# A two-layer decoder on one core: prologue for three attention jobs, other load order, and tail steps in halves

### Which function is being tuned?

```python
# layer 0
a = softmax(q k^T / sqrt(128)) v        # self attention, 16 heads of 8
x1 = layernorm(x + a)
x2 = layernorm(x1 + cross_attention(x1, ctx) )   # 16 heads of 8, with biases and Wo
x3 = layernorm(x2 + moe(x2) + bias)     # 8 experts, top 2, capacity 256, gelu
# layer 1
x4 = layernorm(x3 + windowed_top32_attention(x3))  # window 64, 8 heads of 16, decoder matmul
x5 = layernorm(x4 + softmax(x4 ctx^T) ctx)         # plain attention
out = layernorm(x5 + quantised_ffn(x5)) # 8-bit steps: one maximum over all of x5,
                                        # and one over the whole hidden activation
```

### What does the change do?

The first three jobs' projections, and the first two jobs' values, move from the stages into a prologue on each engine. Job 0 writes its scores to four banks in place of two. On the sync queue the second part of the weights, x by rows and the context move in among the first spreads, and the large loads (layer 1's weights, zeroes for y, two experts' weights, the context by rows) move behind the last spread. Within the stages layernorm steps, max turns and routing stand in another order; the last job's low parts of the probabilities are shared between POOL and VectorE. In the tail the last batch's kept weights, turns, contexts and decoder matmuls go in halves, its result moves from POOL to VectorE, the second half of layer 1's keys is made later, the maximum of x5 is taken in halves, the second bias goes to POOL, and one more all-partition maximum of a constant (`wake`) is made at the start while the other one moves ahead of x5's layernorm.

```diff
-        ROUTED_AT = {B // 2 + 1: (0,), B // 2 + 2: (1, 2), B // 2 + 3: (3,)}
+        ROUTED_EARLY = {B // 2 + 2: 1, B // 2 + 3: 2}
+        ROUTED_LATE = {B // 2 + 1: 0, B // 2 + 3: 3}
...
+        def max_bank(job, j):
+
+            return bank[j] if job.i == 0 else bank[j % 2]
...
-            sp.dma_start(x_all[:], x_rows.rearrange("b t d -> t b d")).then_inc(S("x_loaded"), 16)
-            sp.dma_start(wa[:, COLS_A["wq2"][0]:WIDTH_A], pack_a[:, COLS_A["wq2"][0]:WIDTH_A]).then_inc(S("wa2_loaded"), 16)
-            sp.dma_start(cT_all[:], ctx_cols.rearrange("b d c -> d b c")).then_inc(S("cT_loaded"), 16)
...
-            sp.wait_ge(S("pads_ready"), 2)
-            for i in range(3):
+            def pads(i):
                 for what in ("q", "k"):
                     sp.dma_start(spread_dram[what][i][:, PARTS], pad_row[what][:]).then_inc(S("pads_ready"), 16)
-            spread(JOBS[0])
-            spread(JOBS[1])
-            for what in ("q", "k"):
-                at = COLS_A[f"b{what}2"][0]
-                for gi in range(G):
-                    sp.dma_start(bias_col[what][32 * gi:32 * gi + 32, :],
-                                 pack_a[:, at + gi:at + gi + 1].rearrange("(j r) c -> j r c", r=32)[:, 0:HD, :],
-                                 allow_slow_non_contiguous=True).then_inc(S("bias_loaded"), 16)
-            spread(JOBS[2])
-            spread(JOBS[3])
-            sp.dma_start(wb[:], pack_b).then_inc(S("wb_loaded"), 16)
-            spread(JOBS[4])
-            sp.dma_start(c_all[:], ctx_rows.rearrange("b c d -> c b d")).then_inc(S("c_loaded"), 16)
-            sp.wait_ge(S("pool_consts"), 17)
-            for h in (0, 1):
+
+            def zero_y(h):
+                if h == 0:
+                    sp.wait_ge(S("pool_consts"), 17)
                 sp.dma_start(y_dram[h * TOK:(h + 1) * TOK, :].rearrange("(p r) d -> p (r d)", p=P),
                              zeros[:]).then_inc(S("y_zeroed"), 16)
-            spread(JOBS[5])
-            for p in (0, 1):
-                sp.dma_start(w1_in[p][:], w1[p]).then_inc(S(f"w1_loaded{p}"), 16)
-                sp.dma_start(w2_in[p][:], w2[p]).then_inc(S(f"w2_loaded{p}"), 16)
-            spread(JOBS[6])
-            spread(JOBS[7])
+
+            def load_biases():
+                for what in ("q", "k"):
+                    at = COLS_A[f"b{what}2"][0]
+                    for gi in range(G):
+                        sp.dma_start(bias_col[what][32 * gi:32 * gi + 32, :],
+                                     pack_a[:, at + gi:at + gi + 1].rearrange("(j r) c -> j r c", r=32)[:, 0:HD, :],
+                                     allow_slow_non_contiguous=True).then_inc(S("bias_loaded"), 16)
+
+            def load_expert(e):
+                p = e % 2
+                sp.dma_start(w1_in[p][:], w1[e]).then_inc(S(f"w1_loaded{p}"), 16)
+                sp.dma_start(w2_in[p][:], w2[e]).then_inc(S(f"w2_loaded{p}"), 16)
+
+            sp.wait_ge(S("pads_ready"), 2)
+            pads(0)
+            spread(JOBS[0])
+            pads(1)
+            sp.dma_start(wa[:, COLS_A["wq2"][0]:WIDTH_A], pack_a[:, COLS_A["wq2"][0]:WIDTH_A]).then_inc(S("wa2_loaded"), 16)
+            spread(JOBS[1])
+            pads(2)
+            sp.dma_start(x_all[:], x_rows.rearrange("b t d -> t b d")).then_inc(S("x_loaded"), 16)
+            spread(JOBS[2])
+            sp.dma_start(cT_all[:], ctx_cols.rearrange("b d c -> d b c")).then_inc(S("cT_loaded"), 16)
+            load_biases()
+            for i in range(3, len(JOBS)):
+                spread(JOBS[i])
+            sp.dma_start(wb[:], pack_b).then_inc(S("wb_loaded"), 16)
+            zero_y(0)
+            zero_y(1)
+            load_expert(0)
+            load_expert(1)
+            sp.dma_start(c_all[:], ctx_rows.rearrange("b c d -> c b d")).then_inc(S("c_loaded"), 16)
...
+            def wake():
+                g.partition_all_reduce(woken[:], tiny[:], P, bass.bass_isa.ReduceOp.max).then_inc(S("a_top_ready0"), 1)
+
+            pool.wait_ge(S("pool_consts"), 6)
+            wake()
...
-                for j in (j0, j0 + 1):
+                for j in (j0, j0 + 1)[:1 if job.i == len(JOBS) - 1 else 2]:
...
-            result(PAIRS - 1, 1)
             power4("x4", halves=(1,))
+            pool.wait_ge(S("a_top_ready0"), 1)
+            wake()
...
+            link(g.tensor_scalar(o_step[1][:], w_step[:, FC:FC + 1], a_step[1][:], None, ALU.mult), 1)
+            link(g.tensor_tensor(b_rec[1][:], o_step[1][:], neg_one[:, 0:1], ALU.pow), 2)
+            link(g.tensor_tensor(b_div[1][:], W("b2f"), b_rec[1][:], ALU.mult), 3)
+            link(g.tensor_scalar(b_int[1][:], b_div[1][:], ROUND, ROUND, ALU.add, ALU.subtract), 4)
+            g.tensor_tensor(b_q[1][:], b_int[1][:], o_step[1][:], ALU.mult).then_inc(S("ff_coef_ready"), 1)
...
-                    if m.i + mp + mj > 0:
+                    if m.i == 0 and mp:
+                        pe.wait_ge(S("max_ready"), mj + 2)
+                    elif m.i:
                         pe.wait_ge(S("max_ready"), m.before(mp) * 4 + mj)
...
+                if u and u.i in ROUTED_EARLY:
+                    route(ROUTED_EARLY[u.i])
...
+            for job in JOBS[0:EARLY]:
+                compact(job, "k")
+                compact(job, "q")
+                if job.i < 2:
+                    project_values(job)
             stages(stage)
...
+            def low_probs(job, p, j):
+
+                dve.wait_ge(S("exp_ready"), job.before(p) * 4 + (j + 1))
+                v.tensor_tensor(p_low[p][j][0:job.K], probs[p][j][0:job.K], p_high[p][j][0:job.K], ALU.subtract
+                                ).then_inc(S("last_probs_ready"), 1)
...
-            dve.wait_ge(S("wa2_loaded"), 16)
-            for what in ("k", "q"):
-                v.tensor_copy(narrow["cross"][what][:].rearrange("d (h r) -> d h r", r=HD),
-                              A(WEIGHT["cross"][what]).rearrange("d (h r) -> d h r", r=32)[:, :, 0:HD]
-                              ).then_inc(S("cross_narrow"), 1)
...
+                    if last_batch and q % 2 == 0:
+                        pe.wait_ge(S("keptT_ready"), b * 2 + 1 + q // 2)
...
-            decode(0)
-            window_context(PAIRS - 1, 1)
+            decode(0, (0, 1, 2, 3), 2)
+            pe.wait_ge(S("score_ready"), 2 * B)
+            decode(1, (0, 1), PAIRS - 1)
+            window_context(PAIRS - 1, 1, last_batch=True)
             turn_x4(0)
             turn_sparse(PAIRS - 1)
-            decode(1)
+            decode(1, (2, 3), PAIRS)
...
-            key_half(1)
...
+                for tiles in ((slice(0, NTILE // 2), slice(NTILE // 2, NTILE)) if last_batch else (slice(0, NTILE),)):
+                    v.scalar_tensor_tensor(kept[p][:, tiles], work[p][:, tiles], 1.5 * MASKED, infl[p][:, tiles],
+                                           ALU.is_le, ALU.mult).then_inc(S("kept_ready"), 1)
...
+            def last_result():
+                dve.wait_ge(S("context_ready"), B)
+                dve.wait_ge(S("heb_out_ready"), B)
+                steps.link(v.tensor_tensor(both[1][:], context[1][:], heb_out[1][:], ALU.add))
+                v.tensor_tensor(sparse[1][:], both[1][:], q_tok[1][:], ALU.mult).then_inc(S("sparse_ready"), 1)
...
+            def x5_max(h):
+                dve.wait_ge(S("x5_ready"), 4 * h + 4)
+                steps.add(v.tensor_reduce(x5_top[:, h:h + 1], four(x5_all, h).rearrange("p b d -> p (b d)"), AX.X, ALU.max))
...
+            last_result()
             decoder_stats(1)
             plain_maxima(0)
             decoder_norm(1)
             plain_maxima(1)
             plain_stats(0)
+            x5_apply(0)
             plain_stats(1)
-            for h in (0, 1):
-                layernorm4_apply("x5", h, lambda b: y5[:, b, :], lambda b: x5_all[:, b, :])
+            x5_max(0)
+            x5_apply(1)
+            x5_max(1)
```

More of the change, by code:

```diff
@@ L432, in spread @@
                                 sp.dma_start(rows, job.parts(of, what)).then_inc(S(f"{what}_stored"), 16)
-                if job.i == 0:
-                    sp.wait_ge(S("pads_ready"), 2 + 16 * 6)
-                else:
+                if job.i < 3:
+                    sp.wait_ge(S("pads_ready"), 2 + 32 * (job.i + 1))
+                if job.i:
                     sp.wait_ge(S("spread"), SPREAD_DMAS * job.i)
@@ L541, in stage @@
                     low_probs(x, 0, 0)
[L542 to L545, removed]
                 if x:
@@ L551, in stage @@
                     add_output_bias(w)
+                if u and u.a == "cross":
+                    power(u)
+                if z and z.a == "self":
+                    power(z)
                 if x:
@@ L616, in _ @@
             fetch_keys(0, 1)
+            pool.wait_ge(S("q_coef_ready"), 2)
             key_half(1)
@@ L695, in _, with link @@
                                        ).then_inc(S(f"a_top_ready{i}"), 1)
+            def link(instruction, i):
+                instruction.then_inc(S("bias_step"), 1)
```

(113 more changed lines are left out.)

56 lines of the change are left out of this document (24 added, 32 removed).

### What did one profiled run look like?

How to read it: one execution, slowest core, us unless ns; L and a number is a source line. 1 busy time by engine, 2 the same in 40 slices (tenths; PEclk the granted TensorE clock), 3 DMA queues, 4 the chain that set the end, 5 groups by cost and what they waited for, 6 DMA issues and landing times.

```text
span 406.2 us, 8552 instructions
## 1 busy us (share of the span) xinstructions
PE 248.4 (61%) x2851; PEld 194.0 (48%) x2851; DVE 277.3 (68%) x1308; ACT 162.4 (40%) x306; POOL 194.5 (48%) x267
## 2 busy tenths in 40 slices
PE   2556677568476526999057749678766953864331
PEld 1334455446355315898024638557655842753001
DVE  1267896777472387511276499999999999347686
ACT  2113465446354203432025636637555561131450
POOL 6005678779497017776134257457545633112002
PEclk9999999999999999999656565666587675555556
DMA  8623255521101102543300000000000000000001
GB/s 241 171 85 92 72 190 194 167 75 31 45 27 29 43 9 63 153 147 117 123 0 1 2 2 2 1 2 2 0 0 0 0 1 0 0 2 1 0 0 52
DMA packets 21491, 21.74 MB, mean 54 GB/s; under 512 B 4687, under 2 KB 16569, under 8 KB 21331
## 3 DMA queue, kind: packets, MB, share of 16 engines
q1 hardware_dynamic: 20435, 19.44, 16.2%
q0 software_dynamic: 1024, 1.89, 1.6%
HBM read 14.64 MB, written 6.90 MB: 53 GB/s over the span
## 4 chain that ended last, share of the span: by engine, by line
DVE 41%; PE 28%; DMA 13%; issue 8%; ACT 5%; POOL 2%; SPq 2%; DVEq 0%; POOLq 0%; ACTq 0%
DVE hT L1757 13%; DVE best L1755 10%; DMA q_dram<-low_q 5%; PE bank L934 4%; DMA qT<-q_dram 3%; DVE max L1442 3%; PE bank L947 3%; PE bank L731 3%; PE bank L770 3%; DMA wa<-pack_a 2%; PE bank L979 2%; SPq L432 1%; PE bank L892 1%; DVE h_max L1866 1%; PE bank L818 1%
## 5 line engine op out<-in xcount | busy, mean ns | idle before, releaser
L1442 DVE TENSOR_REDUCE max<-bank 128x4 bf16<-128x512 f32 (+1 forms) x64 | 34.6, 585 | 19.7 <-PE bank L777 19.5
L528 POOL TENSOR_TENSOR parts_all<-probs_all 128x512 bf16<-128x512 f32 (+1 forms) x32 | 32.6, 1037 | 30.6 <-ACT probs_all L1187 30.1
L1757 DVE MATCH_REPLACE8 hT<-best,hT 128x96 f32<-128x96 f32 x192 | 44.0, 241 | 0.0
L770 PE MATMUL bank<-qT,kT 32*128 32x128 bf16 (+1 forms) x256 | 20.1, 306 | 29.1 <-DVE max L1442 17.7
L528 POOL TENSOR_TENSOR parts_all<-probs_odd 128x512 bf16<-128x512 f32 (+1 forms) x32 | 32.5, 1037 | 9.7 <-ACT probs_odd L1187 9.6
L1755 DVE MAX8 best<-hT 128x8 f32<-128x96 f32 x192 | 33.0, 243 | 0.1
L1042 PE MATMUL bank<-wa,kept 128*96 128x128 f32 x64 | 13.4, 378 | 31.6 <-DVE kept L1767 31.6
L579 POOL TENSOR_TENSOR rstd<-var,neg_half 128x4 f32<-128x4 f32 x8 | 8.2, 1028 | 49.4 <-DVE var L1675 49.4
L770 PEld LDWEIGHTS bank<-qT,kT 32*128 32x128 bf16 (+1 forms) x256 | 12.6, 146 | 35.9 <-issue 29.6
L1187 ACT ACTIVATE probs_odd<-bank 128x512 f32<-128x512 f32 (+1 forms) x32 | 17.3, 590 | 30.2 <-PE bank L770 30.2
L1051 PE MATMUL bank<-vw,hid 96*32 96x17 f32 x512 | 24.3, 216 | 5.5 <-ACT hid L1325 5.5
(11 more groups left out here) (315 smaller groups left out, 769.4 us busy)
## 6 DMA issues: line engine op xcount, KB each, us to landing
w_in<-w SPq DMA_DIRECT2D x16, 256.0 KB, 3.1
qT<-q_dram SPq DMA_DIRECT2D x8, 256.0 KB, 2.7
wb<-pack_b SPq DMA_DIRECT2D x1, 1405.5 KB, 6.0
q_dram<-high_q SPq DMA_DIRECT2D x16, 64.0 KB
kT<-k_dram SPq DMA_DIRECT2D x4, 256.0 KB, 2.9
y_dram<-x3T_all SPq DMA_DIRECT2D x2, 512.0 KB, 5.2
xb_dram<-x_all SPq DMA_DIRECT2D x16, 64.0 KB, 1.6
got_all<-y_dram SPq DMA_DIRECT2D x2, 512.0 KB, 4.3
```

Of the source, the lines that this page charges most:

```text
L528: g.tensor_tensor(p_low[p][j][0:job.K], probs[p][j][0:job.K], p_high[p][j][0:job.K], ALU.subtract).then_inc(S("probs_ready"), 1)
L770: last = mm(bank[2 + j % 2][0:e.K, gi * T:(gi + 1) * T], e.kT(ep)[rows, gi, :], e.qT(ep)[rows, gi, :], start=True, stop=True)
L1442: v.tensor_reduce(maxes[p][:, :, 32 * j + MAXROW], bank[j % 2][:, 0:G * job.K].rearrange("q (g k) -> q g k", g=G), AX.X, ALU.max).then_inc ...
L1757: step = v.match_replace(work[p][:, i, :], best[p][:, r, i, :], src[:, i, :], TAKEN)
```

### What were the times without the change?

| what | value |
|---|---|
| median of three runs | 407.45 us |
| profiled execution, own time / span | 408.39 / 406.2 us |
| busy: DVE / PE / POOL / ACT | 277.3 / 248.4 / 194.5 / 162.4 us |
| chain of waits by engine | DVE 41%, PE 28%, DMA 13%, issue 8%, ACT 5% |
| chain: DMA stores q_dram<-low_q, loads qT<-q_dram | 5.5%, 3.3% |
| last window batch: kept L1767, turned L1042, context L1051, decoder L1083 | 0.97, 1.96, 3.05, 2.09 us, one after the other |
| VectorE's sig L1724, 128x16, beside POOL's k_all L609 | 1.12 us; its neighbour L1723 of the same size 0.17 us |

### What was expected?

It took attention to be bound by a round trip (project, store, load back, score), not by an engine. Terms 4 + 4.5 + 4 + 3.5 + 3.3 = 19.3 us led to 388 us, put at 389, between 382 and 397.

### Did it help?

The kernel now needs 1.2% more time.

The changed kernel takes 410.26 us (median of seven runs, 409.98 to 410.46). The kernel before took 405.13 us (median of seven, 401.87 to 407.74). The ratio is 1.0119, with a 95% interval of 1.0086 to 1.0151, so the change made the kernel slower by about 1.2%, where 389 us was forecast.

What follows compares the result with a forecast made beforehand.

Steps and rivals of the forecast that it cites:

- attention stages that wait for each other and late loads for the experts: Slower case: reordered stages wait in all eight jobs, 2.5 us each, last-placed loads delay experts; near 411 us, chance 0.03.
- The rest nets nothing: All edits not given a term of their own, the second bias on GpSimd among them: no net gain or loss.
- The idle 3.30 us behind x5's maximum are saved: Layer 1's tail: issue taken as first all-partition maximum's set-up; moving it into POOL's idle time saves 3.3 us.
- Large loads last, 4.5 us: Query parts' stores: 3.44 us undisturbed, 4.95 and 6.42 us beside large loads; loads last save 1.5 + 3.0 us.
- Start, 4 us: First jobs: no wait for second weight load, about 2.3 us; four banks, up to 2 us; 4 us in all.
- Drain, 4 us: Attention's end: last projection ahead of one routing, the other earlier, 3 us; last low parts on two engines, 1 us.
- The window batch in halves and the later keys, 3.5 us: Layer 1: last window batch in halves, half the decoder matmuls ahead, 2.5 us; later key half 1 us.

### Why was the prediction wrong?

It said 389 us, between 382 and 397, and faster with a chance of 0.94. The kernel took 410.26 us against 405.13 us. The main cause of the slower time is GpSimd's turn-round: behind an all-partition maximum it started no ordinary operation for 6.9 to 7.7 us, and behind ordinary operations no such maximum for 5.6 to 6.3 us, and two edits of the change put this on the path. With the second bias of the feed-forward layer back on VectorE alone the kernel took 405.64 us, and its tail (from x4's second layernorm power to the end) was 6.1 us shorter than the 60.2 us with the change. With the maximum of a constant back behind x5's powers alone it took 407.78 us, and the tail was 3.9 us shorter. With both back it took 404.06 us, 0.7% less than the kernel before, and the tail was 9.5 us shorter. I had given a slower kernel a chance of 0.03, near 411 us, by attention stages that wait for each other and late loads for the experts. That the time came near 411 us is chance: attention ended 5.8 us sooner in the trace, not later.

**"The rest nets nothing."** This is the step that failed at the greatest cost, 6.1 us. I counted the second bias on GpSimd as neutral, as VectorE is relieved of five operations of 0.15 to 0.21 us. On GpSimd the first of them started 7.66 us behind the all-partition maximum that came before it. The bias was ready at 394.2 us. ScalarE adds it ahead of making the third part of the second matmul's input, and so that matmul started at 396.66 us, 11.6 us behind the reciprocal step of the second maximum, in place of 4.6 us before. The row that could have warned me was in the trace before: GpSimd had been idle for 11.02 us between the maximum and the final power, so nothing there showed that an ordinary operation could start sooner.

**The idle 3.30 us behind x5's maximum are saved.** The forecast took them for the set-up of the first all-partition maximum, which an earlier maximum of a constant would pay in GpSimd's idle time. The reading that a set-up hides in them fits the rows: the gap ahead of the first maximum was 5.76 us of GpSimd's idle time. The step that failed is that it is paid once and then stays paid. The changed kernel makes a first maximum at the start (5.61 us of idle time ahead of it) and another ahead of x5's powers (5.86 us), and still has 6.02 us ahead of the real one, since ordinary operations stand between. The early maximum also delayed the first of x5's powers to 362.36 us, 3.55 us behind its variance. I forecast a gain of 3.3 us and it was a loss of 3.9 us. Another 0.9 us of the tail stayed with both edits undone; the rows put it down to the apply of x5's first half, moved ahead of the second half's sums, but no run shows it.

The Trainium skill says in GPSIMD Engine Reference, section 2.1 Instruction dispatch, that the first call to a freshly loaded kernel of GpSimd's cores pays a load of about 6 us that no instruction in the profile shows. The 5.6 to 6.3 us ahead of a maximum here agree with it in size; that they are this load is not shown by any run. By the rows alone, the gap comes back after ordinary operations (6.02 us ahead of the third maximum of the kernel), and the way back takes 6.9 to 7.7 us.

**Large loads last, 4.5 us.** This term was about nothing. The forecast put two slow landings of the last query parts' store, 4.95 us for the fifth job and 6.42 us for the eighth, down to the large loads beside them, without looking whether these were in flight. They were not: layer 1's weights were issued at 49.85 us and landed in 6.0 us, while the fifth job's store was issued at 57.99 us. The last load for the first two experts was issued at 77.49 us, and such a load landed in 3.1 us, while the eighth job's store was issued at 96.39 us. The sync queue's rows before the change:

```profile
49.85 0.43 SPq L458 DMA_DIRECT2D wb<-pack_b  x1
...
57.99 0.53 SPq L432 DMA_DIRECT2D q_dram<-low_q  x1
...
77.49 0.43 SPq L468 DMA_DIRECT2D w_in<-w  x1
...
96.39 0.53 SPq L432 DMA_DIRECT2D q_dram<-low_q  x1
```

With these loads in their old places again the two stores landed in 5.06 and 4.05 us, and with them last in 4.59 to 5.81 us and 4.04 to 5.81 us in six kernels. So the loads are not the cause. The spread between kernels is nearly as large as what I read as contention; why one store took 6.42 us before stays open.

**Start, 4 us.** The direction was right and the size wrong. The first job's maxima started 1.8 us sooner and ended 4.2 us sooner (24.1 us against 28.3 us), but the second job's came only 1.7 us sooner. I named the queue as the limit, but not that the change puts a load of 641.5 KB on it ahead of the second job's stores. With that load up front the same point came 3.1 us sooner still, 4.8 us ahead of the kernel before, and the kernel (with the two edits on GpSimd undone as well) took 398.57 us. The 1.7 us were gone by the fourth job, whose first maxima came at 53.85 us against 53.08 us before: its last store landed in 4.38 us in place of 3.66 us.

**Drain, 4 us.** This held in the main, with 3.1 us. From the last job's first maxima to the routing matrix the kernel before took 40.65 us and all kernels with the change 37.56 to 37.59 us. The last projection now starts 0.06 us behind its input, where it had stood 3.3 us behind two routings.

**The window batch in halves and the later keys, 3.5 us.** From the first window scores to x4's second power the time fell from 130.2 to 127.9 us, 2.4 us, against 2.5 us forecast. From the experts' results to the window scores it fell from 30.0 to 27.2 us, 2.8 us, against 1 us; in the run with both edits put back it was 29.0 us, so part of this one is not steady.

**The experts.** From the routing matrix to the load of the experts' results the changed kernel took 51.9 us against 49.2 us, though no instruction of that stretch was changed. TensorE's granted clock over 140 to 195 us was 0.81 against 1.00, and one group of eight matmuls on the chain took 3.00 us (1.99 us before). That is one candidate for the 2.7 us, and not a settled one: a kernel with the same code took 49.1 us at 0.81, and others 49.8 us at 1.00 and 51.7 us at 0.78. The granted clock is not the cause of the whole result. The seven timed runs of the changed kernel had means of 0.63 to 0.80 and all took 409.98 to 410.46 us, the one at 0.80 among them (410.15 us). The table of stretches shows the same in the attention (stretch, its length, busy time of TensorE, its weight loads, VectorE, ScalarE and GpSimd with counts, granted clock, DMA share, GB/s). Before the change:

```profile
80.00:100.00 20.00, 15.97 (x260) 12.12 (x260) 14.34 (x38) 12.27 (x26) 16.76 (x19) 1.00 0.28 68
```

and after it:

```profile
80.00:100.00 20.00, 16.11 (x262) 12.12 (x261) 15.92 (x40) 12.33 (x26) 17.41 (x19) 0.59 0.24 61
```

TensorE ran as many matmuls there in as much busy time at 0.59 (a mean of the two levels, 1.2 and 2.4 GHz, so mostly the lower one) as at 1.00 (the upper one throughout).

Summed over the trace: 5.8 us won by the routing matrix, 2.7 us lost in the experts, 2.8 and 2.4 us won in layer 1, and 10.5 us lost in the tail, of which 9.5 us are the two edits on GpSimd: -5.8 + 2.7 - 2.8 - 2.4 + 10.5 = +2.2 us. The terms of the forecast add to 19.3 us of gain, so the trace misses them by 21.5 us: 13.8 us in the tail (a gain of 3.3 us forecast), 6.7 us ahead of the routing matrix (12.5 us forecast), 2.7 us in the experts (nothing forecast), less 1.7 us in layer 1, which gave more than its 3.5 us.

### What carries over to other kernels?

Before moving a small operation to GpSimd, look at what GpSimd ran just ahead of it and what it runs next: in this kernel every change between an all-partition maximum and ordinary arithmetic took 5.6 to 7.7 us, and a practice call only helps if nothing ordinary follows it before the real one. Idle time there ahead of an operation can be such a turn-round and is not free time. And before a slow transfer is put down to a large one beside it, check on the queue's rows that the large one is still in flight; here the landing of one and the same store differed by up to 1.8 us between kernels with the same code for it.

### What was not expected of the hardware?

- GpSimd's turn-round has two directions: 5.6 to 6.3 us ahead of an all-partition maximum behind ordinary operations, and 6.9 to 7.7 us ahead of an ordinary operation (a power, or a plain multiplication) behind a maximum. It begins without waiting for the next operation's input: the power at 362.36 us came 6.88 us behind the maximum, though its variance was ready only 3.55 us ahead of it, at 358.8 us.
- The issue of a store can itself be slow while a load is in flight: beside a load of 641.5 KB a pair of stores took 2.50 to 3.36 us to issue in six kernels, and 1.09 us without it. A single store took 0.51 to 1.27 us beside it, and 0.53 us without.
- The landing of the same store of 64 KB, the last job's, took 4.04 to 5.81 us in seven kernels with the same code for it. The 6.42 us of the kernel before are outside this and not explained.
